# Two layers in one block, maxima with their bias on VectorE, the up times gate product ahead of tanh

### What is the reference?

```python
# 4 sequences of 512 tokens, 128 channels
def _L0_attn_ref(x, global_token, qkv_w, proj_w, proj_b):   # 16 heads of 8, a global token ahead
    attn = jnp.einsum('bhqd,bhkd->bhqk', q, k) * scale
    attn = jnp.where(mask, attn, -jnp.inf)                   # blocks of 64, block-causal
    out = softmax(attn) @ v
    return out[:, 1:, :] @ proj_w.T + proj_b
def _L0_ffn_ref(...):                                        # 8 experts, top 2
    gate = jnp.minimum(gu[..., :I], LIMIT)
    up = jnp.clip(gu[..., I:], -LIMIT, LIMIT)
    glu = gate * jax.nn.sigmoid(gate * ALPHA)
    act = (up + 1.0) * glu
    down = act @ down_proj + down_bias
def _L1_attn_ref(x, w_qkv, w_out, rel_bias):                 # 16 heads of 64
    scores = scores + rel_bias[j - i + t - 1]
    return (softmax(scores) @ v) @ w_out.T
def _L1_ffn_ref(...):                                        # 15 experts of 128, top 3, and a shared one

x = x + _L0_attn_ref(norm(x)) * silu(_L0_ffn_ref(norm(x)))
x = x + _L1_attn_ref(norm(x)) * silu(_L1_ffn_ref(norm(x)))
return x
```

### What does the change do?

- Both layers stand in one block. Layer 1's first steps wait on semaphores of layer 0's update, which now comes in two halves of two tiles each; tiles that engines write early in layer 1 are allocated before layer 0 (`Early`).
- Layer 1's maxima: the score matmuls carry no bias; VectorE adds it from the table and takes the maximum in one `tensor_tensor_reduce` for each head. The table has 3 + 2 blocks of 128 columns for a head (3 x 2 before) and 256 zeros.
- Layer 0's maxima of the last tile of rows: one `tensor_tensor_reduce` for each head, which begins from the lone keys' maximum, in place of a `reduce_max` over both and a small maximum (`vector_lone`).
- Experts of layer 0: `up * gate` by GpSimd, then `(tanh + 1) * that` by VectorE; before, `(tanh + 1) * gate` by VectorE, then `* up` by GpSimd. The last unit's is all VectorE's, as before.
- The last group's output, the projection, the last pair of layer 1, the update and the store come in halves.
- The order of steps is new on all engines; no step of other kinds is added. TensorE's warm-up matmuls keep their number.

```diff
@@ attention0
         if rnd == 2:
-            nc.vector.reduce_max(tile3[:, t // 3 % 2], smax[:], AXX).then_inc(s["max_taken"], 1)
+            dve.wait_ge(s["max_taken"], t)
+            for b in range(2):
+                at = 64 * pair + 32 * b
+                ins = nc.vector.tensor_tensor_reduce(
+                    sums[:, b], smax[:, b], k["idle"][:], 1.0,
+                    lone_max[:, g % 2, 2 * pair + b:2 * pair + b + 1], ALU.add, ALU.max,
+                    top[:, g % 2, NT - 1, at:at + 1])
+            ins.then_inc(s["max_taken"], 1)
             return
-    def vector_lone(dve, t):
...
-        nc.vector.tensor_tensor(top[:, g % 2, NT - 1, 64 * pair:64 * pair + 64:32], tile3[:, t // 3 % 2],
-                                lone_max[:, g % 2, 2 * pair:2 * pair + 2], ALU.max
-                                ).then_inc(s["tops_ready"], 1)
@@ experts0
+    def product(eng, on, u):
+        eng.wait_ge(s["up_ready"], u + 1)
+        eng.wait_ge(s["gate_done"], u + 1)
+        on.tensor_tensor(up[:, u % 3, :], up[:, u % 3, :], gate[:, u % 3, :], ALU.mult
+                         ).then_inc(s["product_done"], 1)
-    def vector_glu(dve, u):
+    def vector_hidden(dve, u):
         dve.wait_ge(s["th_done"], u + 1)
-        nc.vector.scalar_tensor_tensor(th[:, u % 3, :], th[:, u % 3, :], 1.0, gate[:, u % 3, :],
-                                       ALU.add, ALU.mult).then_inc(s["glu_done"], 1)
-    def gpsimd_hidden(pool, u):
-        pool.wait_ge(s["up_ready"], u + 1)
-        pool.wait_ge(s["glu_done"], u + 1)
+        dve.wait_ge(s["product_done"], u + 1)
         if u >= 4:
-            pool.wait_ge(s["down_done"], (u - 4) // 2 + 1)
-        nc.gpsimd.tensor_tensor(hid[:, u % 4, :], th[:, u % 3, :], up[:, u % 3, :], ALU.mult
-                                ).then_inc(s["hid_done"], 1)
+            dve.wait_ge(s["down_done"], (u - 4) // 2 + 1)
+        nc.vector.scalar_tensor_tensor(hid[:, u % 4, :], th[:, u % 3, :], 1.0, up[:, u % 3, :],
+                                       ALU.add, ALU.mult).then_inc(s["hid_done"], 1)
@@ update
-    def vector(dve):
+    def vector_gated(dve, r):
+        x, s, rows, ready = parts[r]
         dve.wait_ge(sem["gate_ready"], 1)
-        s_ready(dve)
-        nc.vector.scalar_tensor_tensor(gated[:], s, 0.5, th[:], ALU.mult, ALU.mult
+        ready(dve)
+        nc.vector.scalar_tensor_tensor(gated[:, rows], s, 0.5, th[:, rows], ALU.mult, ALU.mult
                                        ).then_inc(sem["gated"], 1)
-        dve.wait_ge(sem["gated"], 1)
-        nc.vector.tensor_tensor(x, x, gated[:], ALU.add).then_inc(sem["x_ready"], 1)
+    def vector_add(dve, r):
+        x, s, rows, ready = parts[r]
+        dve.wait_ge(sem["gated"], r + 1)
+        nc.vector.tensor_tensor(x, x, gated[:, rows], ALU.add).then_inc(sem["x_ready"], 1)
@@ attention1
+    def bias_rows(h, i):
+        first = h * 3 * P + (i + 2) * P - 1
+        base = han[:, first:first + 1]
+        return bass.AP(base.tensor, base.offset,
+                       [base.ap[0], [HAN - 1 - first, 2], [-1, 2 * P]])
@@ tensor_scores
         for a in range(2):
-            nc.tensor.matmul(smax[:, a, :], qh[half(a), p % 3, i * P:(i + 1) * P],
-                             kh[half(a), p % 3, :], start=True, stop=False)
-        for a in range(2):
-            ins = nc.tensor.matmul(smax[:, a, 0:(i + 1) * P], k["anti16"],
-                                   han[:, 2, 2 * p + a, (1 - i) * P:2 * P], start=False, stop=True)
+            ins = nc.tensor.matmul(smax[:, a, :], qh[half(a), p % 3, i * P:(i + 1) * P],
+                                   kh[half(a), p % 3, :], start=True, stop=True)
@@ vector_maximum
-        nc.vector.reduce_max(mx[:, p % 2, i, 0:P:D1], smax, AXX).then_inc(s["max_taken"], 1)
+        for a in range(2):
+            ins = nc.vector.tensor_tensor_reduce(
+                sums[:, a].rearrange("p (b n) -> p b n", b=2),
+                smax[:, a].rearrange("p (b n) -> p b n", b=2), bias_rows(2 * p + a, i), 1.0,
+                LOWEST, ALU.add, ALU.max, mx[:, p % 2, i, a * D1:a * D1 + 1])
+        ins.then_inc(s["max_taken"], 1)
@@ layer 1, after the update of layer 0
         def _(dve):
             norm["vector_stats"](dve, 0)
+            x_last["vector_gated"](dve)
             norm["vector_aggregate"](dve, 0)
+            x_last["vector_add"](dve)
             norm["vector_variance"](dve, 0)
-            vector_other(dve)
             norm["vector_stats"](dve, 1)
@@ layer 1, the end, TensorE
-            att["tensor_weighted"](pe, 7, 0)
-            att["tensor_weighted"](pe, 7, 1)
+            att["tensor_weighted_last"](pe, 0)
+            att["tensor_weighted_last"](pe, 1)
             moe["tensor_down"](pe, 15)
-            tensor_turn(pe, 7)
+            tensor_turn_last(pe, 0)
+            tensor_turn_last(pe, 1)
             tensor_out(pe, 4)
             tensor_out(pe, 5)
             tensor_out(pe, 6)
-            tensor_out(pe, 7)
+            tensor_out_last(pe, 0)
+            tensor_out_last(pe, 1)
@@ program
-        layer0(nc, m, k, x, w, loaded, ...)
-        layer1(nc, m, k, x, w, loaded, han, out)
+        block = ctx.enter_context(nc.Block())
+        x_last = layer0(nc, m, block, k, x, w, loaded, ...)
+        layer1(nc, early, block, k, x, w, loaded, x_last, han, out)
```

More of the change, by code:

```diff
@@ L33 @@
 NREL = 255
+LOWEST = -3.0e38
+HAN_LOW, HAN_ZEROS = H * 3 * 128, H * 5 * 128
+HAN = HAN_ZEROS + 2 * 128
 LAG1 = 2
@@ L88, in sems, with __init__, sb @@
         return {n: self.sem(f"{prefix}_{n}") for n in names.split()}
+class Early:
+    def __init__(self, m):
+        wide = E1 + 8 - TOP1
+        self.tiles = {name: m.sb(name, shape, dt) for name, shape, dt in (
+            ("n1_stats", [P, NT, 6], F32), ("n1_mv", [P, NT, 2], F32), ("n1_var", [P, NT], F32),
+            ("n1_power", [P, NT], F32), ("n1_rstd", [P, NT], F32), ("g1_rwh", [P, E1], F16),
+            ("g1_rwl", [P, E1], F16), ("g1_row", [P, NO, wide], F32), ("cw1", [P, NO, NE1], F32),
+            ("a1_mx", [P, 2, NO, P], F16), ("e1_wh", [P, 4, C], F16), ("e1_wl", [P, 4, C], F16))}
+    def sb(self, name, shape, dt=F32):
+        return self.tiles[name]
 def three_passes(nc, out, wh, wl, xh, xl, begun=False, xl_ready=lambda: None):
@@ L171, in router @@
     red = m.sb(f"{tag}_red", [P, nt])
-    row = m.sb(f"{tag}_row", [P, nt, wide])
+    row = kept.sb(f"{tag}_row", [P, nt, wide])
     rest = m.sb(f"{tag}_rest", [P, nt, wide])
@@ L571, in tensor_turned, with scalar_kept_last, tensor_turned_last, last @@
         ins.then_inc(s["turned"], 1)
+    def scalar_kept_last(act, r):
+        act.wait_ge(s["pv_done"], 3 * NG0)
+        if r == 0:
+            act.wait_ge(s["turned"], NG0 - 1)
+        nc.scalar.activation(halved(ot[:], r), halved(o, r), ACT.Copy).then_inc(s["o_kept"], 1)
+    def tensor_turned_last(pe, r):
+        pe.wait_ge(s["o_kept"], NG0 + r)
+        pe.wait_ge(s["exp_done"], STEPS)
+        for i in range(HALVES):
+            t = r + NO * i
+            ins = nc.tensor.transpose(st[:, r, i * P:(i + 1) * P], ot[:, t * P:(t + 1) * P], k["id"])
+        ins.then_inc(s["turned"], 1)
+    def last(r):
+        return st[:, r, 0:OWN].rearrange("p (t j d) -> p t j d", t=HALVES, j=G)
+    def vector_inverse_last(dve, r):
+        dve.wait_ge(s["turned"], NG0 + r)
+        nc.vector.reciprocal(r_last[:, r], last(r)[:, :, :, D0]).then_inc(s["r_ready"], 1)
+    def vector_normalise_last(dve, r):
+        dve.wait_ge(s["r_ready"], NG0 + r)
+        nc.vector.tensor_tensor(z0[:, r::NO, H - G:H, :], last(r)[:, :, :, 0:D0],
+                                r_last[:, r].unsqueeze(3).to_broadcast([P, HALVES, G, D0]), ALU.mult
+                                ).then_inc(s["z_ready"], 1)
     def vector_normalise(dve, g):
@@ L785, in layer0 @@
                        lambda pe: pe.wait_ge(att["max_taken"], STEPS), loaded["more"], norm["xn"])
-        zt, proj_out = bank[:, 0, :], bank[:, 5, :].rearrange("p (t c) -> p t c", c=C)
-        upd = update(nc, m, "u0", NT, x[:], proj_out, acc,
-                     moe["gate"][:, 0, :].rearrange("p (t c) -> p t c", c=C), norm["xn"], lambda eng: eng.wait_ge(g["out_ready"], 1),
+        zt = (bank[:, 0, 0:OWN], bank[:, 6, 0:OWN])
+        proj_out = [bank[:, i, 0:OWN].rearrange("p (t c) -> p t c", c=C) for i in (5, 7)]
+        upd = update(nc, m, "u0", acc, moe["gate"][:, 0, :].rearrange("p (t c) -> p t c", c=C),
+                     norm["xn"],
+                     [(x[:, r::NO], proj_out[r], slice(r, NT, NO),
+                       lambda eng, n=r + 1: eng.wait_ge(g["out_ready"], n)) for r in range(NO)],
                      lambda eng: eng.wait_ge(moe["accumulated"], E0))
-        block = ctx.enter_context(nc.Block())
         @block.sync
@@ L845, in tensor_first_keys, with tensor_turn, scalar_turned, tensor_out_bias @@
             proj["tensor"](pe, 1, lambda: pe.wait_ge(g["x_low"], 2))
[L847 to L851, removed]
+        def tensor_turn(pe, r):
```

(118 more changed lines are left out.)

839 lines of the change are left out of this document (425 added, 414 removed).

### What did one profiled run look like?

The page is one execution under the profiler, slowest core; times in us unless marked ns, Lnnn a source line. Parts: engine busy times, 40 slices in busy tenths (PEclk is TensorE's granted clock), DMA queues, the critical chain, the costliest instruction groups (busy, mean ns, idle before and its releaser), DMA issues. The chain is left out here.

```text
span 192.9 us, 4779 instructions; the slowest of 8 cores (189.6 to 192.9 us)
## 1 busy us (share of the span) xinstructions
PE 172.0 (89%) x1857; PEld 110.7 (57%) x1857; DVE 136.0 (70%) x289; ACT 121.1 (63%) x212; POOL 115.0 (60%) x138
## 2 busy tenths in 40 slices
PE   5867889988988899698959978999999999999993
PEld 1333243553635355454547545678787787877892
DVE  0849699889798988642536778875775786786254
ACT  3452646756894979358723163888579567977931
POOL 8948157646889367949493710092936804956840
PEclk9999699999999999889999999999999999999999
DMA  4892389950032002010286000000000000000000
GB/s 122 209 312 75 58 166 270 200 209 2 2 112 82 0 3 82 16 42 0 31 202 260 2 2 3 0 0 3 0 3 3 0 3 0 5 3 0 3 3 29
DMA packets 10790, 12.15 MB, mean 63 GB/s; under 512 B 584, under 2 KB 8952, under 8 KB 10384
## 3 DMA queue, kind: packets, MB, share of 16 engines
q1 hardware_dynamic: 10624, 11.57, 22.4%
q10 hardware_dynamic: 144, 0.28, 0.4%
HBM read 11.67 MB, written 0.17 MB: 61 GB/s over the span
## 5 line engine op out<-in xcount | busy, mean ns | idle before, releaser
L1520 POOL TENSOR_TENSOR a_pl<-a_p,a_ph 128x1024 f16<-128x1024 f32 x16 | 33.9, 2132 | 21.5 <-ACT a_ph L1516 21.3
L668 POOL TENSOR_TENSOR e_hid<-e_th,e_up 128x512 f32<-128x512 f32 x15 | 20.5, 1367 | 16.5 <-issue 8.7
L539 ACT ACTIVATE a_pt<-bank 128x1024 f32<-128x1024 f32 (+2 forms) x24 | 21.2, 882 | 8.8 <-PE bank L526 8.7
L1468 DVE TENSOR_REDUCE a_mx<-bank 128x2 f16<-128x1024 f32 x16 | 19.7, 1230 | 7.3 <-PE bank L1458 7.0
L691 PE MATMUL bank<-w_down,e_hid 128*128 128x128 f32 x128 | 17.7, 296 | 4.9 <-POOL e_hid L668 2.5
L481 DVE TENSOR_REDUCE a_top<-bank 128x2 f16<-128x384 f32 (+2 forms) x24 | 19.0, 822 | 1.6 <-PE bank L463 0.9
L691 PEld LDWEIGHTS bank<-w_down,e_hid 128*128 128x128 f32 x128 | 16.1, 205 | 6.7 <-POOL e_hid L668 3.4
L1510 ACT ACTIVATE a_p<-bank 128x1024 f32<-128x1024 f32 x16 | 16.3, 1022 | 3.5 <-PE bank L1501 2.7
L1516 ACT ACTIVATE a_ph<-a_p 128x1024 f16<-128x1024 f32 x16 | 16.9, 1053 | 0.2
L634 DVE TENSOR_SCALAR e_gate<-bank,more 128x512 f32<-128x512 f32 x16 | 11.9, 745 | 6.3 <-PE bank L96 6.3
L93 PE MATMUL bank<-xh,w_guh 128*128 128x512 f16 x32 | 12.5, 390 | 3.2 <-DVE q L382 2.1
(11 more groups left out here) (230 smaller groups left out, 510.5 us busy)
## 6 DMA issues: line engine op xcount, KB each, us to landing
han<-rb_scratch SPq DMA_DIRECT2D x3, 1024.0 KB, 13.9
w_gu<-in_gu SPq DMA_DIRECT2D x8, 256.0 KB, 6.6
w_late<-in_late SPq DMA_DIRECT2D x16, 128.0 KB, 3.1
w_e<-in_e SPq DMA_DIRECT2D x2, 1024.0 KB, 9.8
w_down<-in_down SPq DMA_DIRECT2D x1, 1024.0 KB, 10.1
more<-in_more SPq DMA_DIRECT2D x1, 553.0 KB, 4.0
first<-in_first ACTq DMA_DIRECT2D x1, 269.5 KB, 3.8
x<-in_x SPq DMA_DIRECT2D x1, 256.0 KB, 3.6
```

What stands on the lines that cost most here:

```text
L539: nc.scalar.activation(pt[:, c % 3, 2 * pair:2 * pair + 2, 0:w], st[:, :, 0:w], ACT.Exp, scale=scale).then_inc(s["exp_done"], 1)
L668: nc.gpsimd.tensor_tensor(hid[:, u % 4, :], th[:, u % 3, :], up[:, u % 3, :], ALU.mult).then_inc(s["hid_done"], 1)
L1468: nc.vector.reduce_max(mx[:, p % 2, i, 0:P:D1], smax, AXX).then_inc(s["max_taken"], 1)
L1520: nc.gpsimd.tensor_tensor(pl[:, p % 2, u], p32[:, p % 2, u], ph[:, p % 2, u], ALU.subtract).then_inc(s["lo_ready"], 1)
```

### What were the times without the change?

| what | value |
|---|---|
| time, median of 3 | 196.05 us (lowest 196.04) |
| profiled execution, own time | 194.8 us |
| its span, slowest core | 192.9 us (cores 189.6 to 192.9) |
| TensorE (PE) busy | 172.0 us, 89% |
| VectorE (DVE) busy | 136.0 us, 70% |
| ScalarE (ACT) busy | 121.1 us, 63% |
| GpSimd (POOL) busy | 115.0 us, 60% |
| last layer-0 instruction on VectorE, end | 105.96 us |

### What was expected?

TensorE was taken to bound layer 1, and chains through VectorE, ScalarE and GpSimd layer 0. Terms 2.2 + 1.5 + 0.8 + 0.7 + 0.6 + 0.4 = 6.2 us took 196.05 to 189.9, set at 190.6 for losses; range 187.0 to 194.8.

### Did it help?

The edit saved 3.5% of the run time.

| | before | after |
|---|---|---|
| executions compared, us | 196.04, 196.05 | 187.80 to 188.77, median 188.44 |
| ratio of after to before | | 0.9654, 95% interval 0.9606 to 0.9702 |
| profiled execution, own time, us | 194.8 | 188.53 |
| its span, slowest core, us | 192.9 | 186.7 |

The account below looks back on a forecast made before the run.

Parts of the forecast that it names:

- the block's end: Between the layers: the wait from x done at 105.96 to the statistics' start at 106.68 goes, 0.7 us gained.
- the output in halves: At the very end: output in halves saves 0.4 us of the last transpose, split and update, before the same store.
- 2.6 us of TensorE columns: Layer 1: 32 bias matmuls of the maxima go, 6,144 columns or about 2.6 us of TensorE; 2.2 us gained net.
- VectorE's price: Layer 1: a pair's maxima take 2.74 against 2.46 us on VectorE, 2.3 us more over eight pairs.
- the strongest rival: Layer 1 follows the loop over maxima, not TensorE's columns; layer 0's gains are eaten, 196.5 us; within 2% given 0.28.
- The product swap: Layer 0's experts: VectorE comes last, GpSimd's product runs beside tanh, cutting TensorE's 2.5 us wait; 1.5 us gained.
- The earlier constants and lone keys: Layer 0: eight lone-key maxima vanish, two-operand maxima cost a little more; with new order and earlier constants, 0.8 us gained.
- Between the layers: From layer 0's x to layer 1's statistics: 0.7 us for the block's end plus 0.6 us for halves and scalings.
- halves and moved scalings: Between the layers: statistics in halves, and two scalings of x moved off this path, give 0.6 us.

### Why was the prediction near in the total and wrong in its terms?

The forecast was 190.6 us in a range of 187.0 to 194.8, faster by over 2%; 188.4 us was measured, faster by 3.5%. That the total came near is in part luck: layer 1 gave more than its term, the stretch between the layers less, and the gain in layer 0 came at another place than forecast. Of the six terms, those for the block's end and for the output in halves were about right.

**Main cause.** Two stretches carry the gain: layer 1's loop, 75.87 to 72.11 us, and the end of layer 0, 10.84 to 7.58 us. Together they are 7.0 of 6.9 us; what is between them gave 0.6, the way to the last exponential of layer 0 lost 0.7, and the very end 0.1. The loop is shorter because 32 bias matmuls are gone from TensorE and because the new order changes its array form less often. Layer 0's end is shorter because the last unit's up is ready ahead of its last tanh.

**Layer 1: 2.6 us of TensorE columns, less a price on VectorE, 2.2 us net.** That matmuls taken from TensorE shorten the loop was right. The step that failed is that the term stopped there and put the new order of layer 1 at nothing; it named a new order only in layer 0's 0.8 us. With layer 1 in its old order the loop took 73.73 us: 2.14 us gained, near the forecast, of which the matmuls are 1.8 and the halved output 0.34; the new order gave 1.62 more. Nor are the two independent. In the new order, the 32 bias matmuls put back alone made the loop 76.48 us for 72.11, and matmuls of zeros of the same size 76.54, whichever maximum VectorE ran: 4.4 us. By columns they are 2.6. A full-array matmul between half-array ones also costs two changes of array form at about 0.10 us each, and these matmuls bring 21 changes in the new order (38 to 59) and none in the old one (51 in both). By that price the 13 changes that the new order saves are 1.3 of its 1.62 us; the rest is open.

**VectorE's price.** The new maximum takes 686 ns, as taken from a subtraction of the same shape, and an 85 ns read of its accumulator comes with it. But the charge of about 0.4 us on the sum was wrong: with a single reduce_max and no bias the loop took 72.06 us. The work that VectorE gained fell into its idle time. This also speaks against the strongest rival, that the loop over maxima sets layer 1: shorter maxima gave it nothing.

**The product swap, 1.5 us, by GpSimd's product running beside tanh.** This step failed. TensorE's wait for that product did go (its idle time ahead of the down matmuls fell from 4.9 to 0.9 us), yet the stretch up to the last exponential of layer 0 took 92.30 us before and 92.97 after. Part of that is work moved ahead of this point, part a wait that the forecast did not have: the new order of ScalarE converts late weights ahead of the third exponential, when they have only just arrived or not yet, and waits up to 5.5 us for them. The third exponential starts at 42.0 us for 36.1. The loads of the bias table are queued ahead of these weights. Issued later, they let the third exponential start at 37.1 us, but then the weights behind them were late for a worse place, by 10 us, and the kernel was 7 us slower. So loads set part of the stretch; which order of loads would have kept the gain is open.

The swap alone, in the old order, made the kernel about 20 us slower (217.4 us): VectorE then waits for GpSimd, and the last unit's clamp, product and hidden come one after the other. The gain is at the end of layer 0, where the new order evicts the last up at 90.50 us, 5.3 us ahead of the last tanh, and before it stood behind it: from the last tanh to the down matmuls it is 1.40 us for 3.98. By rows, the old formula in that place would need one more VectorE operation of about 0.7 us, so the swap's own share is an estimated 0.7 us and the order's the rest; no run separated them in the new order. Another 0.8 us, as a mean over cores, is the clock: on four of eight cores the down matmuls behind the old gap took 2.9 to 3.2 us instead of 2.05, and the stage 11.6 us instead of 10.0.

**The earlier constants and lone keys, 0.8 us.** Nothing of it is seen: the load of the constants ("more") took 6.8 us to land for 4.0, and the first stage is not shorter. No run tested the eight small maxima, 2.8 us busy, that are gone.

**Between the layers, 1.3 us: 0.7 for the block's end, 0.6 for halves and moved scalings.** The stretch gave 0.64 us. The timeline of VectorE after, from the gated product to the statistics of layer 1:

```profile
102.70 0.42 DVE L800 SCALAR_TENSOR_TENSOR n_xn<-bank,e_gate 128x256 f32<-128x256 f32 x1
...
103.62 0.49 DVE L143 BATCH_NORM_STATS2 n_stats<-x 128x6 f32<-128x128 f32 x2
```

The gap of 0.71 us ahead of the statistics is gone. From the gated product to the end of the normalisation it is 4.70 us (102.70 to 107.40) for 5.68 (104.55 to 110.23), so 1.0 us came; the way from there to the first maximum grew by 0.3 us. In the rows the half-wise transposes and splits follow one behind the other there; no run tested whether this is why.

**The end in halves, 0.4 us.** About right. From the last matmul of the weighted values to the update, then the update itself, after and before:

```profile
181.19 0.20 PE L1625 MATMUL bank<-a_v,a_ph 128*128 128x65 f16 x1
...
183.59 0.49 DVE L800 SCALAR_TENSOR_TENSOR other<-bank,u_th 128x128 f32<-128x128 f32 x2
183.99 0.48 DVE L806 TENSOR_TENSOR own<-own,other 128x128 f32<-128x128 f32 x2
```

```profile
186.95 0.20 PE L1536 MATMUL bank<-a_v,a_ph 128*128 128x65 f16 x1
...
189.91 0.42 DVE L748 SCALAR_TENSOR_TENSOR other<-bank,u_th 128x256 f32<-128x256 f32 x1 [0.29 <-PE bank L1750]
190.37 0.42 DVE L751 TENSOR_TENSOR own<-own,other 128x256 f32<-128x256 f32 x1
```

Up to the update it is 2.40 us for 2.96, and 2.62 with layer 1 in its old order and the halves kept. These 0.56 us are counted in the loop above: 0.34 of them come with the halves, 0.22 with the order. The update itself gained nothing, 0.88 us both from start to end: both halves become ready together, and four operations of half the size take as long as two. From the gated product to the end it is 3.13 us for 3.03.

### What carries over to other kernels?

Where TensorE is the limit and works in several array forms, price a matmul by its columns and by the changes of form that it causes, and put matmuls of one form side by side: here a change costs about 0.10 us, as much as 240 columns at 2.4 GHz. A matmul's price then depends on its neighbours: the same 32 cost about 2 us in one order and 4.4 in the other. A step that moves work off a wait in the middle gains nothing while something else, here the arrival of weights, sets that stretch; look at the last unit before a join, where nothing can overlap, and have all but its last input ready early. A change of dataflow and the order made for it are one change: alone, in the old order, this one cost 10%.

### What did the runs show of the hardware?

A change between 128*128 and 64*128 matmuls costs TensorE 0.10 us each way (starts 0.31 to 0.32 us apart for 0.22), as rows of the changed kernel and of the one with the bias matmuls put back show.

VectorE stands while GpSimd works, where both read two SBUF operands. The hidden operation takes 0.69 us alone and 925 ns on average after the change, where the same kind took 701 ns before. Timelines of GpSimd and of VectorE after:

```profile
88.58 1.27 POOL L712 TENSOR_TENSOR e_up<-e_up,e_gate 128x512 f32<-128x512 f32 x1
```

```profile
88.89 1.50 DVE L728 SCALAR_TENSOR_TENSOR e_hid<-e_th,e_up 128x512 f32<-128x512 f32 x1
```

GpSimd ends at 89.85, VectorE 0.54 us later, which is most of its own work of 0.69: it had stood. The product at 93.58 with 1.74 us ends 0.54 us behind a GpSimd operation too (93.52 + 1.26). Over 16 hidden operations that is 3.6 us, which the forecast left out. The Trainium skill, "SBUF — State Buffer", section "SBUF: two separate sides", calls the pair of ports that the two engines share an exclusive lock, held for a whole instruction; the trace agrees.

The same kind of gap cost clock on some cores and not on others: with TensorE busy for 0.88 of 4 us on the slowest core, the next 4 us ran at a granted clock of 0.63; with 1.59 and 1.62 us busy two cores fell to 0.57, and with 1.22 us another kept 1.00.

A `tensor_tensor_reduce` over 128x512 with one operand in PSUM takes 686 ns, with its 16-bit table read backwards, and is followed by an 85 ns read of the accumulator.
